# A prologue with four part buffers and one order table, and weights fetched from two queues

**Trace summary.** The page is one execution under the profiler, slowest core; times in us unless marked ns, Lnnn a source line. Parts: engine busy times, 40 slices in busy tenths (PEclk is TensorE's granted clock), DMA queues, the critical chain, the costliest instruction groups (busy, mean ns, idle before and its releaser), DMA issues. The chain is left out here.

```text
span 1389.9 us, 23834 instructions
## 1 busy us (share of the span) xinstructions
PE 1262.6 (91%) x8112; PEld 517.6 (37%) x8113; DVE 726.7 (52%) x1948; ACT 1051.5 (76%) x1419; POOL 633.8 (46%) x745
## 2 busy tenths in 40 slices
PE   7969999999999999999999999999978858789880
PEld 4712222322222322322323232223345646657540
DVE  5625545454554555546455444444235476676664
ACT  4558898988989899898998999999954435534532
POOL 2535444544445444454444444554204534324574
PEclk9979999999999999999999999999979988999995
DMA  7666566755567655676655675466952335557842
GB/s 204 232 188 173 129 152 160 153 152 134 133 164 152 161 114 152 143 162 163 132 152 129 157 143 111 94 145 135 253 117 76 100 105 166 162 189 230 263 124 90
DMA packets 141006, 211.89 MB, mean 152 GB/s; under 512 B 56848, under 2 KB 102544, under 8 KB 132624
## 3 DMA queue, kind: packets, MB, share of 16 engines
q1 hardware_dynamic: 134352, 192.99, 56.2%
q0 software_dynamic: 6144, 16.79, 3.7%
q10 hardware_dynamic: 384, 0.52, 0.1%
HBM read 147.32 MB, written 67.11 MB: 154 GB/s over the span
## 5 line engine op out<-in xcount | busy, mean ns | idle before, releaser
L826 ACT ACTIVATE work<-ps 128x1024 f32<-128x1024 f32 (+1 forms) x1024 | 858.0, 933 | 90.8 <-PE ps L737 45.8
L749 PE MATMUL ps<-work 128*32 128x512 f32 x4096 | 548.3, 607 | 0.9
L590 POOL TENSOR_TENSOR work<-work 128x512 f32<-128x512 f32 x248 | 257.9, 1040 | 381.8 <-DVE work L632 380.6
L737 PE MATMUL ps<-Q_st,K_st 64*128 64x512 f32 x2048 | 386.0, 452 | 19.3 <-POOL work L575 14.0
L737 PEld LDWEIGHTS ps<-Q_st,K_st 64*128 64x128 f32 x2048 | 166.4, 185 | 438.1 <-ACT work L826 373.0
L624 DVE TENSOR_TENSOR ps<-ps,small 128x256 f32<-128x256 f32 (+1 forms) x512 | 184.6, 360 | 252.4 <-PE ps L737 252.2
L632 DVE TENSOR_SCALAR work<-ps 128x512 f32<-128x512 f32 x248 | 171.1, 690 | 226.0 <-PE ps L737 226.0
L592 POOL TENSOR_SCALAR work<-work 128x512 f32<-128x512 f32 x248 | 163.1, 658 | 21.7
L749 PEld LDWEIGHTS ps<-work 128*32 128x32 f32 x4096 | 81.8, 108 | 172.5 <-issue 161.2
L2204 POOL DMA_INDIRECT xT<-y_dram,decay x64 | 65.7, 1026 | 61.2 <-DMA xT<-y_dram,decay 30.9
L2186 POOL DMA_INDIRECT xs_dram<-part,decay x64 | 66.8, 1044 | 56.1 <-DMA xs_dram<-part,decay 24.9
(11 more groups left out here) (184 smaller groups left out, 1140.0 us busy)
## 6 DMA issues: line engine op xcount, KB each, us to landing
K_st<-halves_dram SPq DMA_DIRECT2D x248, 256.0 KB, 6.0
halves_dram<-work SPq DMA_DIRECT2D x64, 512.0 KB, 3.9
Q_st<-halves_dram SPq DMA_DIRECT2D x248, 128.0 KB, 6.3
work<-xs_dram SPq DMA_DIRECT2D x96, 128.0 KB, 2.9
y_dram<-work SPq DMA_DIRECT2D x48, 256.0 KB, 3.0
work<-in_L_attn_x SPq DMA_DIRECT2D x16, 512.0 KB, 4.7
attn_dram<-work SPq DMA_DIRECT2D x16, 256.0 KB, 6.9
work<-attn_dram SPq DMA_DIRECT2D x8, 512.0 KB, 4.5
```

The lines of the kernel that those rows point to most:

```text
L590: nc.gpsimd.tensor_tensor(p, p, p, ALU.mult).then_inc(s_["far_sq"], 1)
L737: m = nc.tensor.matmul(ps[:, half_of(turn, s, k) + c % 2], K_st[tile, par, a, kt * P:(kt + 1) * P], Q_st[tile, par, a, half * CH:(half + 1 ...
L749: m = nc.tensor.matmul(ps[STRIP * c:STRIP * (c + 1), ACC + par], Vg[:, par, kt], probs[:, probs_of(turn, s), chunk(c)], start=s == 0, stop ...
L826: nc.scalar.activation(probs[:, probs_of(turn, s), chunks[0] * CH:(chunks[-1] + 1) * CH], src, ACT.Exp, scale=SCALE).then_inc(s_["exp_done ...
```

**Starting point.**

| what | value |
|---|---|
| measured, median of three | 1402.25 us |
| span of the profiled execution | 1389.9 us |
| busy share of the span: PE, ACT, DVE, POOL | 91%, 76%, 52%, 46% |
| weights landed, first VectorE work on them | 7.22 us |
| TensorE busy from 24 to 60 us | all of it |
| TensorE idle between prologue and attention | 14.0 us, up to 82.54 us |
| granted clock from 64 to 72, and from 76 to 88 us | 1.00 and 0.50 |

**Reference program.**

```python
def reference(x, W_q, W_k, W_v, W_o, W_down_kv, W_up_k, W_up_v, ...):   # x: (2, 2048, 256), 16 heads of 16
    h = layernorm(x)
    q, k, v = h @ W_q, h @ W_k, h @ W_v
    latent = (k + v) @ W_down_kv                 # 64 wide
    k_rec, v_rec = heads(latent @ W_up_k), heads(latent @ W_up_v)
    scores = einsum("bhqd,bhkd->bhqk", heads(q), k_rec) / sqrt(256)
    scores = scores * exp(-0.01 * abs(t_q - t_k))
    out = einsum("bhqk,bhkd->bhqd", softmax(scores), v_rec)
    x = x + layernorm(merge(out) @ W_o)
    return x + layernorm(mixture_of_experts(layernorm(x)))   # 16 routed experts, top 2, and 2 shared
```

**Patch.** The eight preparations go through four part buffers: the two of before, and two more in the half of `K_st` that attention fills later. Each buffer has its own semaphore for its stores. VectorE and GpSimd follow one table, `STEPS`, in which the two preparations of a block stand right behind its projections. SyncE fetches the key and value weights first; ScalarE's queue fetches the other four, and only the first two are awaited by the first sum. The loads of the first head's tiles are placed anew: ScalarE issues four key loads inside its loop, where it issued eight behind it.

```diff
+    spare = K_st[:, 1].rearrange("p a s -> p (a s)").bitcast(F32).rearrange("p (w a i s) -> p w a i s", w=2, a=2, i=2)
+    part_of = lambda k: (part, spare)[k // 2 % 2][:, k % 2]
-    parts_out = [sem(f"p_out{i}") for i in range(2)]
+    parts_out = [[sem(f"p_out{i}{j}") for j in range(2)] for i in range(2)]
+    def stored(eng, which, c):
+        eng.wait_ge(parts_out[which][c % 2], 2 * 16 * (c // 2 + 1))
+    STEPS = [("S", 0), ("S", 1), ("W", 0), ("S", 2), ("S", 3), ("P", 0), ("P", 1), ("S", 4), ("P", 2), ("P", 3),
+             ("S", 5), ("P", 4), ("P", 5), ("S", 6), ("P", 6), ("S", 7), ("P", 7)]
...
         def _(sp):
-            sp.dma_start(ident[:, :], io["c_ident"]).then_inc(ident_in, 16)
-            for dst, name in ((w_k, "L0_attn_W_k"), (w_v, "L0_attn_W_v"), (w_dn, "L0_attn_W_down_kv"), (w_q, "L0_attn_W_q")):
-                sp.dma_start(dst, rows(io[name])).then_inc(w_in, 16)
-            sp.dma_start(w_uk[0:LAT], io["L0_attn_W_up_k"]).then_inc(w_in, 16)
-            sp.dma_start(w_uv[0:LAT], io["L0_attn_W_up_v"]).then_inc(w_in, 16)
+            sp.dma_start(w_k, rows(io["L0_attn_W_k"])).then_inc(kv_in, 16)
+            sp.dma_start(w_v, rows(io["L0_attn_W_v"])).then_inc(kv_in, 16)
+            sp.dma_start(ident[:, :], io["c_ident"]).then_inc(ident_in, 16)
...
             for k in range(2 * QC):
                 sp.wait_ge(prep_sb, k + 1)
                 c, which = divmod(k, 2)
-                store_halves(sp, halves_dram, part, slice(0, P), c, which, parts_out[which])
-                if k in (2, 5, 6):
-                    load_first_queries(sp, Q_st, halves_dram, max(0, k - 4), stack_in)
-                elif k in (3, 4):
-                    load_first_keys(sp, K_st, halves_dram, 0, k - 3, stack_in)
-            sp.wait_ge(parts_out[0], 2 * 16 * QC)
+                store_halves(sp, halves_dram, part_of(k), slice(0, P), c, which, parts_out[which][c % 2])
+                if k in (1, 3, 5):
+                    stored(sp, 0, k // 2)
+                    load_first_queries(sp, Q_st, halves_dram, k // 2, stack_in)
+                elif k in (2, 4):
+                    stored(sp, 1, 0)
+                    load_first_keys(sp, K_st, halves_dram, 0, k // 2 - 1, stack_in)
+                elif k == 6:
+                    stored(sp, 1, 1)
+                    load_first_keys(sp, K_st, halves_dram, 1, 1, late_keys[1])
+            stored(sp, 0, QC - 1)
             load_first_queries(sp, Q_st, halves_dram, QC - 1, stack_in)
...
             def prepare(k):
...
-                if k >= 2:
-                    dve.wait_ge(parts_out[which], 2 * 16 * (k // 2))
...
+                if k >= 4:
+                    stored(dve, which, c - 2)
                 nc.vector.tensor_copy(pt[:, :, 0].bitcast(F32R), split[k % 2]).then_inc(prep_link, 1)
...
-            dve.wait_ge(w_in, 6 * 16)
+            dve.wait_ge(kv_in, 2 * 16)
             nc.vector.tensor_tensor(w_kv, w_k, w_v, ALU.add).then_inc(kv_sum, 1)
+            for what, n in STEPS:
+                if what == "S":
+                    block_statistics(n)
+                elif what == "W":
+                    dve.wait_ge(w_in, 4 * 16)
+                    nc.vector.tensor_copy(w_qk[:, 0], w_q)
                     dve.wait_ge(eff_ps, 1)
+                    nc.vector.tensor_copy(w_veff, ps[:, 3, :].rearrange("p (k n) -> p k n", k=KD))
+                    nc.vector.tensor_copy(w_qk[:, 1], ps[:, 2, :].rearrange("p (k n) -> p k n", k=KD)).then_inc(eff_sb, 1)
+                else:
+                    if n == 0:
                         dve.wait_ge(dec_in, 9 * 16)
+                    prepare(n)
...
             pe.wait_ge(kvT_sb, 1)
+            pe.wait_ge(w_in, 4 * 16)
...
         def _(act):
+            act.dma_start(w_dn, rows(io["L0_attn_W_down_kv"])).then_inc(w_in, 16)
+            act.dma_start(w_uk[0:LAT], io["L0_attn_W_up_k"]).then_inc(w_in, 16)
+            act.dma_start(w_uv[0:LAT], io["L0_attn_W_up_v"]).then_inc(w_in, 16)
+            act.dma_start(w_q, rows(io["L0_attn_W_q"])).then_inc(w_in, 16)
...
                 values(n, 1)
-            act.wait_ge(prep_sb, 6)
-            for a in range(2):
-                load_first_keys(act, K_st, halves_dram, 1, a, late_keys[1])
+                if n == NB - 2:
+                    stored(act, 1, 1)
+                    load_first_keys(act, K_st, halves_dram, 1, 0, late_keys[1])
```

More of the change, by code:

```diff
@@ L139, in load_stack, with store_halves @@
             sp.dma_start(stack[row * HD:(row + count) * HD, par, kind, :], parts).then_inc(done, 16)
-def store_halves(sp, halves_dram, part, rows, c, which, done):
+def store_halves(sp, halves_dram, pt, rows, c, which, done):
     at = (c % 2) * (S // 2) + (c // 2) * CH if which == 0 else c * CH
@@ L147, in store_halves @@
         dst = halves_dram[2 * which + a].rearrange("h d i s -> (h d) i s")[rows, :, cols]
-        sp.dma_start(dst, part[:, which, a]).then_inc(done, 16)
+        sp.dma_start(dst, pt[:, a]).then_inc(done, 16)
 def load_halves(sp, K_st, Q_st, halves_dram, m, par, done):
@@ L209, in prologue @@
     part = carve(work, 13312, 2, 2, 2, CH)
+    spare = K_st[:, 1].rearrange("p a s -> p (a s)").bitcast(F32).rearrange("p (w a i s) -> p w a i s", w=2, a=2, i=2)
+    part_of = lambda k: (part, spare)[k // 2 % 2][:, k % 2]
     Vg, vg_set = carve(work, 10240, 2, KT, STRIP), sem("vg_set")
     late_keys = [sem(f"p_late_keys{c}") for c in range(QC)]
-    ident_in, w_in, dec_in = sem("ident_in"), sem("w_in"), sem("dec_in")
+    ident_in, kv_in, w_in, dec_in = sem("ident_in"), sem("kv_in"), sem("w_in"), sem("dec_in")
     x_in = [sem(f"x_in{i}") for i in range(4)]
@@ L248, in _ @@
                 c, which = divmod(k, 2)
-                store_halves(sp, halves_dram, part, slice(0, P), c, which, parts_out[which])
-                if k in (2, 5, 6):
-                    load_first_queries(sp, Q_st, halves_dram, max(0, k - 4), stack_in)
-                elif k in (3, 4):
-                    load_first_keys(sp, K_st, halves_dram, 0, k - 3, stack_in)
-            sp.wait_ge(parts_out[0], 2 * 16 * QC)
-            load_first_queries(sp, Q_st, halves_dram, QC - 1, stack_in)
-            sp.wait_ge(parts_out[1], 2 * 16 * QC)
-            sp.wait_ge(w_in, 6 * 16)
+                store_halves(sp, halves_dram, part_of(k), slice(0, P), c, which, parts_out[which][c % 2])
[9 more added lines that the diff above has]
+            stored(sp, 0, QC - 1)
+            load_first_queries(sp, Q_st, halves_dram, QC - 1, stack_in)
+            for c in (QC - 2, QC - 1):
+                for which in range(2):
+                    stored(sp, which, c)
+            sp.wait_ge(kv_in, 2 * 16)
+            sp.wait_ge(w_in, 4 * 16)
             sp.wait_ge(dec_in, 9 * 16)
@@ L265, in _ @@
             pool.wait_ge(half_set, 1)
[L266 to L276, removed]
+            for what, n in STEPS:
+                if what == "S":
+                    pool.wait_ge(var_eps, n + 1)
+                    nc.gpsimd.tensor_tensor(rs[:, n], ve[:, n], mhalf, ALU.pow).then_inc(shift_c, 1)
+                    pool.wait_ge(shift_c, n + 1)
+                    nc.gpsimd.tensor_tensor(shift[:, n], neg_mean[:, n], rs[:, n], ALU.mult).then_inc(rstd, 1)
+                elif what == "W":
                     pool.wait_ge(eff_sb, 1)
                     nc.gpsimd.tensor_copy(w_unit[:, :, :, :], w_qk[:, :, :, 0:P]).then_inc(w_set, 1)
[L279 to L282, removed]
+                else:
+                    pt = part_of(n)
+                    pool.wait_ge(prep_link, n + 1)
+                    nc.gpsimd.tensor_tensor(pt[:, :, 1].bitcast(F32R), split[n % 2], pt[:, :, 0], ALU.subtract).then_inc(prep_sb, 1)
             pool.wait_ge(xn_ready, NB)
@@ L294, in prepare @@
                 c, which = divmod(k, 2)
-                pt = part[:, which]
+                pt = part_of(k)
                 src = ps[:, k % 4]
@@ L306, in prepare, with block_statistics @@
                 nc.vector.tensor_tensor(bound[:, which:which + 1], bound[:, which:which + 1], bound_new[:, which:which + 1], ALU.max)
+                if k >= 4:
+                    stored(dve, which, c - 2)
                 nc.vector.tensor_copy(pt[:, :, 0].bitcast(F32R), split[k % 2]).then_inc(prep_link, 1)
-            nc.vector.memset(bound, 0.0).then_inc(bound_set, 1)
-            dve.wait_ge(bound_set, 1)
-            dve.wait_ge(w_in, 6 * 16)
-            nc.vector.tensor_tensor(w_kv, w_k, w_v, ALU.add).then_inc(kv_sum, 1)
-            nc.vector.tensor_copy(w_qk[:, 0], w_q)
-            for n in range(NB):
+            def block_statistics(n):
                 dve.wait_ge(x_in[n % 4], 16 * (n // 4 + 1))
@@ L325, in _ @@
                 nc.vector.tensor_scalar(ve[:, n], mv[:, n, :, 1], LN_EPS, None, ALU.add).then_inc(var_eps, 1)
-                if n == 1:
+            nc.vector.memset(bound, 0.0).then_inc(bound_set, 1)
+            dve.wait_ge(bound_set, 1)
+            dve.wait_ge(kv_in, 2 * 16)
```

(17 more changed lines are left out.)

**Forecast.** TensorE was taken to set the prologue's pace until about 68.5 us, then a tail of store waits. Gains of 11.1 + 2.3 - 0.5 + 1 = 13.9 us turn 1402.25 into 1388.4 us, range 1383 to 1394 us.

**After the run.** The kernel now needs 0.73% less time.

The changed kernel takes 1389.53 us (median of seven runs, 1387.88 to 1395.06) against 1402.25 us; the ratio is 0.9927, with a 95% interval of 0.9904 to 0.9951. That is about 0.7% faster, or some 10 us with 7 to 13 inside the interval; the two medians lie 12.7 us apart.

A forecast was written before the change was run, and what follows sets the result against it.

The forecast's parts named there:

- the tail: Prologue's end, behind TensorE's pace until about 68.5 us: preparations wait for stores; four buffers and earlier preparations remove it, 11.1 us.
- the block ends with ScalarE's last copy: End of the prologue: with last queries loaded near 66 us, ScalarE's last copy of values comes last.
- The 2.2 us: ScalarE's last copy to attention's first matmul: 1.35 us from GpSimd's first instruction, some 0.8 us for the block's end.
- the start: First sum awaits fewer weights and starts near 4.5 instead of 7.22 us; of 2.7 us, 2.3 us counted as gain.
- The 0.5 us: ScalarE's loop: four key loads take some 2.6 us of issue and push its last copies back by about 0.5 us.
- the clock: Before attention: the clock, 0.50 from 76 to 88 us, should not fall over a 3 us gap; gain 1 us.
- The way to the other side: Reordered preparations delay VectorE's statistics of blocks 4 to 7; TensorE waits, the prologue grows by 3 us, giving 1405 us.

**Why the time came out inside the range, and which steps missed.**

**Main cause.** Attention's first matmul starts 8.4 us earlier, at 74.17 us instead of 82.54 us, mainly because VectorE no longer stands still in a preparation until an earlier store of the same buffer has landed. Before, that wait came ahead of the multiplications, and preparations shared two buffers, so multiplying (about 2 us), rounding, subtracting (2.4 us), storing and landing (4.6 us) lay one behind the other. The waits in the kernel before, their total in us, number and longest:

```profile
DVE work L302 <- DMA halves_dram<-work: 12.4, 4, 4.3
```

Of the stretch from SyncE's first store to the first matmul, 48.06 us long, the runs took these parts away one at a time:

| kernel | stretch us | saved us | VectorE's waits for stores, us |
|---|---|---|---|
| before the change | 48.06 | | 12.4 |
| loads in their new places, weights from two queues | 47.80 | 0.3 | 12.5 |
| and the wait moved behind the multiplications | 44.44 | 3.4 | 7.1 |
| and four buffers | 41.70 | 2.7 | none |
| and the order table, a block's preparations right behind its projections (the whole change) | 41.12 | 0.6 | none |

These are single profiled executions, so the steps of 0.3 and 0.6 us may be none. The rest of the 8.4 us, 1.4 us, is the earlier first store. The timings agree as far as they reach: with the wait ahead of the multiplications, two buffers and the old order the kernel took 0.9982 of the time before (0.9961 to 1.0002), with the wait alone moved 0.9940 (0.9917 to 0.9963), and with the whole change 0.9927 (0.9904 to 0.9951). The last two intervals overlap, so only the traces tell the worth of the buffers.

How the 6.7 us divide depends on the order in which the parts are added. With the order table put in before the buffers, the stretch went from 44.44 to 43.05 and 41.12 us: 1.4 us for the table, 1.9 us for the buffers. And the late wait and the buffers remove the same waits. In the changed kernel VectorE came to the heads of the last four preparations at 42.05, 44.63, 50.23 and 55.36 us. Of the stores that they depend on, three had landed by 40.01, 43.01 and 47.58 us, when SyncE, which awaits them too, issued the next loads; the fourth had been out for 7.8 us, and no store there took more than 6.8 us to land. So with four buffers the wait would have cost nothing at its old place either. That is read from the trace; four buffers with the early wait were not run.

**Right: the tail was made of waits for stores, and shortening it shortens the kernel.** VectorE's 12.4 us of such waits are gone from its list, and the first matmul comes earlier. The Trainium skill advises on its page "DMA: Bandwidth & Descriptors", under "Rules for kernel authors": "Issue the DMA early, do compute, wait on its semaphore late". The trace agrees: on two buffers, moving one wait behind the work that did not need it gave 3.4 us.

**Missed: that the tail leaves the path and the block ends with ScalarE's last copy.** The gap between ScalarE's last copy and attention's first matmul was to shrink from 13.3 to 2.2 us, by 11.1 us; it shrank to 6.4 us, by 6.9 us. The 2.2 us were not the error: with the order table on two buffers ScalarE's copy did come last, and the gap was 1.6 us. What failed is that something else still came last. The estimate had the last preparation stored near 59 us, and it was ready at 60.5 us, but SyncE's queue stored it at 64.84 us. From its third store on, until 69.30 us, the queue issues without a pause longer than 0.1 us: a store takes it about 1.2 us and four small loads 3.0 to 3.9 us. The time in which a queue issues was not in the sum. Whether all of it is the queue's own or part is held up by the transfers is open: four query loads took it 1.73 us at 40.01 us and 2.98 to 3.16 us later, and the 16 DMA engines were busy for 0.90 and 0.92 of the time from 35 to 45 and 45 to 55 us. With four of those loads moved behind the last query loads the stretch was 39.46 us, 1.7 us shorter and not by the 3.9 us that they take to issue, since the next wait showed: the last query loads stood until the store issued at 61.02 us had landed at 67.25 us. So the end is held first by the queue and right behind it by the way through DRAM, 2.8 us behind ScalarE's last copy even then (69.56 us against 72.33 us for attention's first instruction).

**Mis-sized: the start.** It was put at 2.3 us and came to 1.4 us in this trace. The first sum did start 2.3 us earlier, but the identity matrix then took 4.0 us to land instead of 1.9 us and the query weights held TensorE for another 1.2 us, which left a lead of 1.8 us. Another 0.6 us went where TensorE transposed the second block, eight transposes in 1.68 us instead of 1.10 us, for a cause that stays open. With all weights in one queue again, the first matmul came at 76.35 us with an unchanged stretch of 41.26 us, so what the start gives does reach the end. The size varies: over six kernels with two queues the first store came at 32.84 to 34.60 us (33.64 us on average), with one queue at 34.48 and 35.09 us, each in one execution. On the same page, under "Issuing engines are not separate DMA queues", the Trainium skill says that transfers issued from several engines run on the same 16 DMA engines and save only the sequencer's time to issue. The trace agrees: the weights and the first four token blocks were all issued by 4.36 us instead of 6.82 us, and the query weights took 5.4 us to land instead of 3.3 us. The 0.5 us that four key loads in ScalarE's loop were to cost did not show: its last copy came 1.4 us earlier, just as TensorE's last projection did.

**Missed: the clock.** It was expected to hold over a pause of 3 us, for a gain of 1 us. The pause was 7.1 us, and the granted clock of the kernel after is 0.69 from 68 to 72 us and 0.50 from 72 to 80 us, and from its first matmul to its first projection attention takes 15.65 us, where it took 15.34 us. Nothing came of this term. Nor is a pause of 3 us shown to be safe: in the kernel with the order table on two buffers the clock fell to 0.50 behind pauses of 3.65 and 2.30 us.

**The total.** The terms said 13.9 us and 1388.4 us; the first matmul says 8.4 us, the timings some 10 us, and the median was 1389.53 us. The 13.9 us lie outside the 7 to 13 us of the timings. With 8.4 us the time would have been 1393.9 us, at the very end of the range. That the median came so near the forecast is luck: the two medians differ by 12.7 us, more than the traces show of the prologue, within the uncertainty of the timing.

**The way to the other side was real, but not here.** The fear was that preparations hold up the statistics, and these TensorE, so that the prologue grows. With that order on two buffers the first half happened: ScalarE stood 3.66 us for one block's scale and shift, TensorE stood 3.65 us, the granted clock fell to 0.50 behind that, and ScalarE's last copy came at 75.63 us instead of 67.77 us. The prologue did not grow by it: the first matmul came at 77.24 us, as with the old order on two buffers (77.28 us), and the kernel took 0.9942 of the time before. With four buffers nothing of this shows.

**What to carry to other kernels.**

Put the wait for a buffer at the instruction that writes it, behind all work that does not, before spending memory on further buffers: here that took away half of what the stretch lost in all, 3.4 us, at no cost, and two further buffers the other 2.7 us. Parts that remove the same wait have no worth of their own: measure them in more than one order, or say which one came first. When a chain of stores and reloads is released, price the issuing queue too (here 4.2 to 5.1 us for the two halves of one store and four loads), and behind it the landing of the store, before declaring the compute engines the new limit. Where unrelated stages vary by more than the change can give, read the change by a mark in the trace, such as the first instruction of the next stage.

**What the runs showed of the hardware.**

The granted clock fell behind short pauses of TensorE too. With the order table on two buffers TensorE stood 3.65 us inside the prologue, up to 61.40 us; the clock was 0.50 (1.2 GHz) from 61 to 67 us, though TensorE was at work again, and 1.00 from 68 us on. The eight transposes and sixteen projections behind the pause took 7.3 us where they took 4.4 us without it. So a pause of 3.65 us put TensorE back by some 6.6 us.

```profile
60.00:61.00 1.00, 0.00 (x0) 0.00 (x0) 1.00 (x4) 1.00 (x4) 0.99 (x1) 0.80 1.02 389
61.00:62.00 1.00, 0.60 (x3) 0.60 (x4) 0.93 (x6) 0.88 (x4) 1.00 (x1) 0.50 1.05 391
...
66.00:67.00 1.00, 1.00 (x4) 0.73 (x4) 0.00 (x0) 0.19 (x1) 1.00 (x1) 0.50 1.01 328
...
68.00:69.00 1.00, 1.00 (x8) 0.85 (x7) 0.00 (x0) 0.07 (x1) 0.52 (x2) 1.00 0.44 150
```

The same kernel stood only 2.30 us between prologue and attention, and the clock fell again. Its windows (in both lists: window, its length, busy time of PE, PEld, DVE, ACT and POOL with counts, granted clock, DMA share, GB/s):

```profile
70.00:74.00 4.00, 4.00 (x20) 3.51 (x20) 0.00 (x0) 1.20 (x4) 0.00 (x0) 1.00 0.81 232
74.00:78.00 4.00, 1.70 (x11) 1.03 (x9) 0.22 (x1) 1.45 (x5) 0.84 (x3) 0.96 0.20 59
78.00:82.00 4.00, 3.55 (x18) 1.09 (x14) 2.74 (x6) 3.60 (x6) 3.26 (x5) 0.50 0.35 100
```

TensorE had been busy up to the pause, and was busy for 0.63 to 0.93 of each microsecond from 77 to 80 us. From its first matmul to the first projection attention took 14.68 us there, and 14.78 us behind a pause of 5.42 us where the last key loads were moved behind the last query loads, against 15.34 us behind 14.02 us before the change: a shorter pause gave at most 0.7 us.

The time from a store's issue to its landing is not one number: in the changed kernel it was 3.1 to 6.8 us, with a median of 4.6 us, as in the kernel before.
